# Masked attention's projection fused with the norm behind it, attention layers and expert biases reordered

## The chip, the cores and the metric

The kernel runs on one core of a Trainium2 chip. The metric is the device time of one execution in microseconds. Five engines run their own instruction queues and meet only at semaphores: TensorE (PE, matmuls and transposes into PSUM), VectorE (DVE), ScalarE (ACT), GpSimd (POOL) and SyncE (SP, which here only issues DMAs).

## The reference

512 tokens (8 batches of 64) of width 512 pass six layers, each added to x and each but the last behind a layer norm: attention over a context of 1601 rows; self-attention with 16 heads of 32 ("att0"); a mixture of 8 experts, top 2, with a shared expert; masked attention over the context; self-attention with value heads of 256 and leaky ReLU ("att1"); three blocks of quantized linears with LoRA. What the change touches, cut to its core:

```python
# att0 and att1 (per head; att1 bends qkv and the projection with leaky_relu)
attn = softmax(q @ k.T * scale);  x = x + (attn @ v) @ Wo + bo
# experts
for W1, B1, W2, B2, W3, B3, c in experts:          # c: the token's weight for this expert, or 0
    y += c[:, None] * ((silu(xt @ W1 + B1) * (xt @ W3 + B3)) @ W2 + B2)
z = silu(xt @ sw1 + sb1) * (xt @ sw3 + sb3) @ sw2 + sb2
# masked attention ends with its output projection; att1's norm follows
x = x + out @ wo_k + wo_b;  xn = (x - mean(x)) / sqrt(var(x) + 1e-5)
```

## The kernel before

Everything is fp32. A matmul of two fp32 matrices is split by `three`: each operand is a high part (fp32r, rounded by an ACT copy) and a low part (the difference, by DVE or POOL), and three products hi x hi, hi x lo, lo x hi are summed in PSUM. So each weight passes a load (SP), a high split (ACT) and a low split (POOL in the attentions, DVE in the experts) before PE may use it. Tokens go in four tiles of 128 (`NT`), features in four slices of 128 (`KT`). Orders are written out by hand per engine; each stage is a `Block`, and between two blocks all engines meet at a barrier, with some semaphores cleared.

`layernorm` (from line 77) is a block of its own: statistics of the four tiles, one root on ACT, four normalised tiles `xn`, then per tile four transposes on PE, a high copy on ACT and a low part on DVE, giving `xT_hi` and `xT_lo`. It takes `prefetch` (loads), `on_act` and `on_pool` of the stage behind it and runs them beside the norm.

`head_attention` (from line 383) is used twice: narrow (att0, heads of 32) and wide (att1, value heads of 256, `rectified`: queries, keys and values are bent by a scalar_tensor_tensor on DVE). Heads go in four groups of four (g = 0..3). Per group: `query_key(g)`, 24 matmuls of 512 columns into two banks, moved by ACT to `qk`; `scores(g)`, 64x64 matmuls (32 calls, 64 in the trace); `below_maximum` on DVE (maximum and subtraction, per half); `exps` on ACT; `to_shares` on DVE (sum, reciprocal, two multiplies per half) into `probs`; `turn(g)`, 16 transposes, moved by ACT to `pT`; `outputs(g)`; ACT and DVE split the result into `o_hi`, `o_lo`; `project(g)` sums into `ps_y`. Values: four tiles of 12 matmuls in att0, eight for each group in att1. `qk`, the raw and split q/k weights, `sc` and `probs` have one buffer each. PSUM has `ps_y` (four banks) and a ring of four banks `ps_r`; a list `order` gives each item its bank, and PE waits until the item that held the bank has been moved out. In the before kernel PE runs q(0), s(0), all values, q(1), and then for each group turn(g), scores(g+1), outputs(g), with projects and the next group's work behind. POOL makes the low parts of all weights (`wv_low`, `wo_low`, `qk_low`).

`experts` (from line 909) runs 19 units: four with the shared expert over the four token tiles and 15 with routed experts over gathered rows. A unit is up (w1, w3), silu, multiply, `turn_hidden`, down (w2). Each of the three products adds its bias by one more matmul, `biased` (L1476): a 128x128 pick matrix times the split biases. SP streams the weights through a ring of four raw buffers, 1024 KB each. In unit 0 DVE also works out who goes where: `choose_two`, and after `hidden(0)` `give_slots`, which ends in `slot_i`. PE is in the order up(0), the counts for the slots, turn_hidden(0), up(1), down(0), and so on.

`masked_context_attention` leaves its result in `ahead.q`; SP has loaded the projection's weights into `ahead.raw_w`. `project_attended` (L2039) is a block: ACT and DVE split both operands by slices k, DVE adds the bias to the four tiles of x (L2072), PE makes four groups of 12 matmuls (L2087), DVE adds each to x (L2076). After its barrier, `layernorm` "ln4" with att1's loads.

## Time and profile before

| | us |
|---|---|
| three timed runs, median (lowest, highest) | 1700.02 (1698.26, 1702.77) |
| the profiled execution, own time | 1702.87 |
| its span in the trace | 1701.1 |
| PE busy in the span | 1584.0 (93%) |
| DVE, ACT, POOL busy | 954.3, 670.4, 297.1 |
| mean granted clock of PE, share of full speed | 0.968 |

A busy time counts an engine's instructions without their waits. PE's matmuls overlap, so a 512-column matmul shown with 0.39 us starts 0.227 us after the one before it; starts are to be compared, not durations. A PE clock of 1.00 is 2.4 GHz; the other level is half of it. An idle time in square brackets stands before the instruction and names what ended it. Instruction names end in the line number of the kernel.

### The profile page before, as it was taken

How to read it: one execution, taken by the hardware profiler on the slowest of the kernel's cores; microseconds unless marked ns; L12 is line 12 of the kernel's file. 1: busy time of each engine (PE TensorE's matmuls, PEld its weight loads, DVE VectorE, ACT ScalarE, POOL GpSimd, SP SyncE). 2: the span in 40 equal slices, each digit the busy share in tenths (PEclk: the TensorE clock that was granted, in tenths of full speed). 3: DMA queues.
4: the chain of work that ended last, by engine and by line, in shares of the span. 5: the costliest groups of instructions: out<-in, count | busy, mean ns of one | idle time of the engine just before them, and what ended most of it. 6: DMA issues, size and time to landing. Idle time of an engine off the chain costs nothing. (4 is left out here: it accounts for less than half of the span.)

```text
span 1701.1 us, 31322 instructions
## 1 busy us (share of the span) xinstructions
PE 1584.0 (93%) x13067; PEld 1241.8 (73%) x13067; DVE 954.3 (56%) x1728; ACT 670.4 (39%) x1004; POOL 297.1 (17%) x221
## 2 busy tenths in 40 slices
PE   6997869999899999999999999999996899997898
PEld 3454758888768878788887878888875787785665
DVE  3233667888636556554655646455466845444765
ACT  2222344777414435233343533434334213212553
POOL 0002223345210000000000000000002424314552
PEclk9997989999999999999999999999997999999899
DMA  9975035999711303022130312204003221212530
GB/s 346 371 249 183 28 124 211 350 365 354 250 39 40 79 8 93 19 68 51 39 79 1 81 38 60 59 25 99 1 2 137 87 78 60 100 38 75 175 118 25
DMA packets 92169, 195.82 MB, mean 115 GB/s; under 512 B 11495, under 2 KB 46951, under 8 KB 83710
## 3 DMA queue, kind: packets, MB, share of 16 engines
q1 hardware_dynamic: 88990, 183.68, 33.1%
q0 software_dynamic: 3040, 10.15, 1.5%
q8 instruction: 104, 1.70, 0.4%
q14 instruction: 35, 0.29, 0.1%
HBM read 182.61 MB, written 11.20 MB: 114 GB/s over the span
## 5 line engine op out<-in xcount | busy, mean ns | idle before, releaser
L1817 DVE CUSTOM_DVE_ANT_0 ahead_pr<-cross_ps_s,ahead_mask 128x400 f32<-128x400 f32 (+2 forms) x256 | 134.5, 571 | 78.1 <-PE cross_ps_s L1949 77.7
L1938 PE MATMUL cross_ps_r<-ahead_wv_hi,ahead_T_hi 128*128 128x512 f32 (+1 forms) x416 | 171.3, 412 | 2.5 <-PEq L71 2.5
L1929 PE MATMUL cross_ps_r<-ahead_T_hi,ahead_wk_hi 128*128 128x400 f32 (+1 forms) x480 | 171.7, 358 | 0.0
L1929 PE MATMUL cross_ps_r<-ahead_T_lo,ahead_wk_hi 128*128 128x400 f32 (+1 forms) x480 | 166.1, 346 | 0.0
L1929 PE MATMUL cross_ps_r<-ahead_T_hi,ahead_wk_lo 128*128 128x400 f32 (+1 forms) x480 | 165.6, 345 | 0.0
L1938 PE MATMUL cross_ps_r<-ahead_wv_lo,ahead_T_hi 128*128 128x512 f32 (+1 forms) x416 | 165.0, 397 | 0.0
L1938 PE MATMUL cross_ps_r<-ahead_wv_hi,ahead_T_lo 128*128 128x512 f32 (+1 forms) x416 | 165.0, 397 | 0.0
L1730 ACT ACTIVATE ahead_keys<-cross_ps_r,ahead_bk 128x400 f32<-128x400 f32 (+1 forms) x120 | 71.5, 596 | 216.2 <-PE cross_ps_r L1929 216.0
L1807 DVE TENSOR_TENSOR ahead_vals<-cross_ps_r,ahead_bv 128x512 f32<-128x512 f32 (+1 forms) x104 | 71.7, 689 | 145.0 <-PE cross_ps_r L1938 142.1
L1749 ACT ACTIVATE ahead_pT<-cross_ps_r 128x512 f32<-128x512 f32 (+1 forms) x184 | 88.5, 514 | 161.5 <-PE cross_ps_r L1961 160.9
L2502 POOL TENSOR_SCALAR ahead_mask<-ahead_mask 128x1601 f32<-128x1601 int32 x8 | 18.1, 2268 | 702.5 <-DMA ahead_mask<-in_mask 680.9
L1736 ACT ACTIVATE ahead_pr<-ahead_pr,ahead_nmax 128x1601 f32<-128x1601 f32 x64 | 103.9, 1626 | 73.6 <-DVE ahead_nmax L1824 73.6
L1833 DVE SCALAR_TENSOR_TENSOR ahead_pr<-ahead_pr,ahead_rinv,ahead_gn 128x1601 f32<-128x1601 f32 x64 | 127.7, 1995 | 2.8
L1961 PE MATMUL cross_ps_r<-all_ident,ahead_pr 128*128 128x128 f32 (+1 forms) x832 | 116.2, 277 | 5.2 <-ACT ahead_keys L1730 3.3
L1028 DVE TENSOR_TENSOR moe_w_lo<-moe_raw,moe_w_hi 128x2048 fp32r<-128x2048 f32 (+1 forms) x49 | 109.7, 2241 | 13.6 <-ACT moe_w_hi L1019 13.3
L1961 PEld LDWEIGHTS cross_ps_r<-all_ident,ahead_pr 128*128 128x128 f32 (+1 forms) x832 | 94.3, 140 | 21.0 <-ACT ahead_keys L1730 5.0
L1929 PEld LDWEIGHTS cross_ps_r<-ahead_T_hi,ahead_wk_hi 128*128 128x128 f32 x480 | 90.3, 188 | 19.5 <-issue 13.1
L1938 PEld LDWEIGHTS cross_ps_r<-ahead_wv_hi,ahead_T_hi 128*128 128x128 f32 (+1 forms) x416 | 77.0, 185 | 30.8 <-issue 7.9
L1019 ACT ACTIVATE moe_w_hi<-moe_raw 128x2048 fp32r<-128x2048 f32 x48 | 91.6, 1914 | 15.5 <-DMA moe_raw<-in_w 8.5
L1938 PEld LDWEIGHTS cross_ps_r<-ahead_wv_hi,ahead_T_lo 128*128 128x128 f32 (+1 forms) x416 | 77.2, 186 | 20.2
L1929 PEld LDWEIGHTS cross_ps_r<-ahead_T_hi,ahead_wk_lo 128*128 128x128 f32 x480 | 90.5, 189 | 0.0
L1929 PEld LDWEIGHTS cross_ps_r<-ahead_T_lo,ahead_wk_hi 128*128 128x128 f32 x480 | 90.3, 188 | 0.3
(395 smaller groups left out, 3252.6 us busy)
## 6 DMA issues: line engine op xcount, KB each, us to landing
moe_raw<-in_w SPq DMA_DIRECT2D x48, 1024.0 KB, 7.2
ctx_raw_T<-in_ctxT SPq DMA_DIRECT2D x24, 1024.0 KB, 14.6
ahead_raw_T<-in_ctxT SPq DMA_DIRECT2D x43, 400.0 KB, 4.0
ctx_rows_first<-in_ctxN SPq DMA_DIRECT2D x8, 1024.0 KB, 10.2
att_raw_v<-in_a_wv SPq DMA_DIRECT2D x8, 1024.0 KB
att_raw_o<-in_a_wo SPq DMA_DIRECT2D x16, 512.0 KB, 4.3
ahead_raw_T<-in_ctxT SPq DMA_DIRECT2D x16, 402.0 KB, 6.8
ahead_mask<-in_mask SPq DMA_DIRECT2D x16, 400.2 KB, 5.2
```

The costliest lines, as they stand in the source:

```text
L1019: act.activation(w_hi[i][w % 2][:, :, :], raw[n % RAW][:, :, :], ACT.Copy).then_inc(w_hi_ready, 1)
L1028: return engine.tensor_tensor(w_lo[i][w % 2][:, ks, :], raw[n % RAW][:, ks, :], as_f32(w_hi[i][w % 2][:, ks, :]), ALU.subtract)
L1730: act.activation(keys_sb[:, a, chunk(c)], ps_r[:, bank_of["k", b, gg, c, a], 0:CHW[c]], ACT.Identity, bias=bk[:, 2 * gg + a:2 * gg + a + 1 ...
L1736: act.activation(pr[:, h, :], pr[:, h, :], ACT.Exp, bias=nmax[:, h:h + 1], accum_out=rsum[:, h:h + 1]).then_inc(exp_ready, 1)
L1749: act.activation(pT[0:JR[j0], n % SLOTS, u, 0:j1 - j0, :], ps_r[0:JR[j0], bank_of["t", b, gg, jg, u], 0:(j1 - j0) * P].rearrange("p (j q) ...
L1807: dve.tensor_tensor(vals_sb[0:r, j, :], ps_r[0:r, bank_of["v", b, j], :], bv[0:r, :], ALU.add).then_inc(v_ready, 1)
L1817: dve.tensor_tensor_reduce(pr[:, h, cols], ps_s[:, h, 0:CHV[c]], neg[:, cols], 1.0, LOW, ALU.add, ALU.max, cmax[:, h, c:c + 1]).then_inc(m ...
L1833: dve.scalar_tensor_tensor(out=pr[:, h, :], in0=pr[:, h, :], scalar=rinv[:, h:h + 1], in1=gn[:, :], op0=ALU.mult, op1=ALU.mult).then_inc(s ...
L1929: mm = pe.matmul(ps_r[:, at, 0:CHW[c]], w, t, start=(k == 0 and n == 0), stop=(k == KT - 1 and n == 2))
L1938: mm = pe.matmul(ps_r[0:r, at, :], t, w, start=(k == 0 and n == 0), stop=(k == KT - 1 and n == 2))
L1961: mm = pe.transpose(ps_r[0:JR[j], at, (j - j0) * P:(j - j0) * P + P], pr[:, u, j * P:j * P + JR[j]], ident[:, :])
L2502: pool.tensor_scalar(self.neg, self.mask[:, :], -1.0, 1.0e9, ALU.add, ALU.mult).then_inc(self.neg_ready, 1)
```

## The change

1. **head_attention, narrow.** Two buffers for the q/k weights, `qk`, `sc` and `probs` (`TWO = 2`); two q/k loads ahead. The two halves of the scores share one pair of banks, and both are awaited before the first maximum. The order of every engine is written out anew: values, scores, queries and projects of different groups alternate.
2. **head_attention, wide.** v(0,0) between q(0) and s(0); two of the eight first value tiles after turn(0); the last project of a group is held back and runs in two halves around the next group's scores; the split of the weights it frees moves behind it.
3. **experts.** The w2 bias of the routed units is no longer added there. `give_shares` makes a table of 9 columns (the token's weight for each expert, and 1 for the shared one); PE transposes it after turn_hidden(0), ACT and DVE split it into `share_T`, and one matmul in each of the four shared units adds all biases at once.
4. **project_attended and the norm.** One block, by tiles: add, statistics, root, normalise, transpose, split of tile t beside the projection of tile t + 2. Its split operands lie in att1's weight buffers, and att1's first weights (wqk, wv) are loaded and split in it.

The core of the diff:

```diff
 def head_attention(...):
+    TWO = 1 if wide else 2
-        for g in range(NG):     # narrow order of banks
-                order += ts + ss + [("o", g, 0)] + [("q", g + 2, i) for i in range(2) if g < NG - 2]
+            for kind, g in (("q", 0), ("v", 0), ("s", 0), ("q", 1), ("v", 1), ("s", 1), ("q", 2), ("t", 0), ("v", 2), ("s", 2), ("v", 3),
+                            ("q", 3), ("o", 0), ("t", 1), ("s", 3), ("o", 1), ("t", 2), ("o", 2), ("t", 3), ("o", 3)):
...
+        def prefetch(sp, small_free=None):
+            for g in range(TWO):
+                load_qk(sp, g)
+            if small_free is not None:
+                load_v(sp, 0)
+                small_free(sp)
+        def early_act(act):
+            split_qk(act, 0)
+            if wide:
+                split_v(act, 0)
         def early_pool(pool):
             pool.memset(probs[:, 0, :, :, :], 0.0).then_inc(zero_ready, 1)
             qk_low(pool, 0)
+            if not wide:
+                pool.memset(probs[:, 1, :, :, :], 0.0).then_inc(zero_ready, 1)
+        norm(prefetch, early_act, early_pool, *room)
...
         def _(pe):      # wide
                 query_key(0)
+                values(0, 0)
                 scores(0)
+                for n in range(1, VN - LATE):      # LATE = 2
+                    values(0, n)
                 for g in range(NG):
                     if not last:
                         query_key(g + 1)
                     turn(g)
+                    if g:
+                        project(g - 1, HG - 1, range(0, NT // 2))
+                    else:
+                        for n in range(VN - LATE, VN):
+                            values(0, n)
                     if not last:
                         scores(g + 1)
+                    if g:
+                        project(g - 1, HG - 1, range(NT // 2, NT))
                     for h in range(HG):
                         outputs(g, h)
...
 def experts(...):
+            def give_shares():
+                tt(slots[:, :, :], mine[:, 0, :, :], mine[:, 1, :, :], ALU.add)
+                dve.wait_ge(share_ready, 2)
+                dve.tensor_tensor(share[:, :, 0:NR], pr[:, :, :], slots[:, :, :], ALU.mult).then_inc(share_ready, 1)
...
-                biased(ps_y[:, u % 2, :], w, 2, u == 0 or u >= SHARED).then_inc(down_done, 1)
+                if u < SHARED:
+                    if u == 0:
+                        pe.wait_ge(share_T_ready, 2)
+                        pe.wait_ge(bias_ready, 3)
+                    mm = pe.matmul(ps_y[:, u % 2, :], share_T[:, u * P:u * P + P], bias[:, 2, :], start=False, stop=True)
+                mm.then_inc(down_done, 1)
...
                 turn_hidden(u)
+                if u == 0:
+                    pe.wait_ge(share_ready, 3)
+                    for t in range(NT):
+                        mm = pe.transpose(ps_w[0:NE, t * P:t * P + P], share[:, t, :], ident[:, :])
+                    mm.then_inc(share_turned, 1)
...
-def project_attended(nc, stage, x, att, raw, loaded, bias):
+def project_attended(nc, stage, x, att, raw, loaded, bias, xn, xT_hi, xT_lo, ident, prefetch, on_act, on_pool, a_hi, a_lo, w_hi, w_lo, bo):
         def _(sp):
-            sp.dma_start(bo[:, :], bias.to_broadcast([P, D])).then_inc(bo_loaded, 16)
+            sp.dma_start(bo, bias.to_broadcast([P, D])).then_inc(bo_loaded, 16)
+            prefetch(sp, lambda sp: sp.wait_ge(w_lo_ready, KT))
+        def _(pool):
+            pool.wait_ge(a_lo_ready, KT)
+            on_pool(pool)
```

ACT in att0. Before, from the first queries of the stage to the shares of group 1 (att_qk: queries and keys moved; att_sc: exponentials; att_pT: transposed shares; att_o_hi: outputs):

```order
32 L562 ACTIVATE att_qk<-att_ps_r,att_bqk_sb 128x512 x2
33 L498 ACTIVATE att_qk_hi<-att_raw_qk 128x1024
34 L568 ACT_TABLE_LOAD
35 L568 ACTIVATE att_sc<-att_sc 128x512 x2
36 L553 ACTIVATE att_wo_hi<-att_raw_o 128x512 x4
37 L562 ACTIVATE att_qk<-att_ps_r,att_bqk_sb 128x512 x2
38 L498 ACTIVATE att_qk_hi<-att_raw_qk 128x1024
39 L574 ACTIVATE att_pT<-att_ps_r 128x512 x4
40 L587 ACTIVATE att_o_hi<-att_ps_r 128x512
41 L568 ACTIVATE att_sc<-att_sc 128x512 x2
```

Now:

```order
33 L593 ACTIVATE att_qk<-att_ps_r,att_bqk_sb 128x512 x2
34 L514 ACTIVATE att_qk_hi<-att_raw_qk 128x1024
35 L584 ACTIVATE att_wo_hi<-att_raw_o 128x512 x4
36 L599 ACT_TABLE_LOAD
37 L599 ACTIVATE att_sc<-att_sc 128x512 x2
38 L593 ACTIVATE att_qk<-att_ps_r,att_bqk_sb 128x512 x2
39 L514 ACTIVATE att_qk_hi<-att_raw_qk 128x1024
40 L599 ACTIVATE att_sc<-att_sc 128x512 x2
41 L593 ACTIVATE att_qk<-att_ps_r,att_bqk_sb 128x512 x2
42 L605 ACTIVATE att_pT<-att_ps_r 128x512 x4
43 L599 ACTIVATE att_sc<-att_sc 128x512 x2
```

Moved: the exponentials of groups 1 and 2 come before the shares of group 0 and the outputs of group 0 later than both; the q/k weights of groups 2 and 3 are split before them too.

PE in att0, before, at the turn of group 0 and what follows it (L829 turn, L810 scores, L852 outputs, L798 the first of 24 query and key matmuls):

```order
138 L829 MATMUL att_ps_r<-all_ident,att_probs 128x128 x16
139 L810 MATMUL att_ps_r<-att_qk 64x64 x32
140 L852 MATMUL att_ps_r<-att_pT,att_v 32x128 x16
141 L798 MATMUL att_ps_r<-second_xT_hi,att_qk_hi 128x512
142 L798 MATMUL att_ps_r<-second_xT_lo,att_qk_hi 128x512
```

Now, from the same place (L898 turn, L890 values, L879 scores, L862 queries and keys), one line of each group of wide matmuls:

```order
139 L898 MATMUL att_ps_r<-all_ident,att_probs 128x128 x16
140 L890 MATMUL att_ps_r<-att_wv_hi,second_xT_hi 128x512
...
152 L879 MATMUL att_ps_r<-att_qk 64x64 x32
153 L890 MATMUL att_ps_r<-att_wv_hi,second_xT_hi 128x512
...
165 L862 MATMUL att_ps_r<-second_xT_hi,att_qk_hi 128x512
...
189 L921 MATMUL att_ps_r<-att_pT,att_v 32x128 x16
190 L898 MATMUL att_ps_r<-all_ident,att_probs 128x128 x16
191 L879 MATMUL att_ps_r<-att_qk 64x64 x32
192 L935 MATMUL att_ps_y<-att_wo_hi,att_o_hi 128x512
```

Moved: a value tile or a query group stands on both sides of the scores, and the outputs of group 0 come after the queries of group 3.

DVE in the experts, unit 0, before, from the end of give_slots (moe_slot_i) on:

```order
148 L1356 CAST moe_slot_i<-moe_slot_of 128x8
149 L1288 TENSOR_TENSOR moe_hT_lo<-moe_ps_h,moe_hT_hi 128x512
150 L1379 TENSOR_TENSOR moe_bias<-moe_xs,moe_bias 9x512
151 L1028 TENSOR_TENSOR moe_w_lo_0<-moe_raw_1168,moe_w_hi_0 128x2048
152 L1279 TENSOR_TENSOR moe_h<-moe_ps_u,moe_gated 128x512
```

Now, from the same place:

```order
150 L1459 CAST moe_slot_i<-moe_slot_of 128x8
151 L1371 TENSOR_TENSOR moe_slots<-moe_mine 128x32
152 L1487 TENSOR_TENSOR moe_share<-moe_pr,moe_slots 128x4x8
153 L1391 TENSOR_TENSOR moe_hT_lo<-moe_ps_h,moe_hT_hi 128x512
154 L1482 TENSOR_TENSOR moe_bias<-moe_xs,moe_bias 9x512
155 L1497 CAST moe_bias<-moe_bias 9x512
156 L1120 TENSOR_TENSOR moe_w_lo_0<-moe_raw_1168,moe_w_hi_0 128x2048
157 L1492 TENSOR_TENSOR moe_share_T<-moe_ps_w,moe_share_T 9x512
```

New are the two steps behind moe_slot_i, for the second of which PE waits ahead of up(1), the copy into moe_bias and the subtraction into moe_share_T.

DVE in the projection and the norm, before, from the bias adds to the last low part:

```order
1162 L2072 TENSOR_TENSOR all_x<-all_x,po_bo 128x512 x4
1163 L2076 TENSOR_TENSOR all_x<-all_x,po_ps 128x512 x4
1164 L2041 UNCONDITIONAL_BRANCH
1165 L106 UNCONDITIONAL_BRANCH
1166 L111 BN_STATS ln_stats<-all_x 128x6 x4
1167 L114 BN_AGGR ln_mv<-ln_stats 128x2 x4
1168 L116 TENSOR_SCALAR ln_var<-ln_mv 128x4
1169 L118 RECIPROCAL ln_rstd<-ln_std 128x4
1170 L121 TENSOR_SCALAR last_xn<-all_x,ln_mv,ln_rstd 128x512 x4
1171 L127 TENSOR_TENSOR last_xT_lo<-ln_turned,last_xT_hi 128x4x128 x4
```

Now, for tiles 1 and 2:

```order
1177 L2232 BN_AGGR po_mv<-po_stats 128x2
1178 L2234 TENSOR_SCALAR po_var<-po_mv 128x1
1179 L2238 RECIPROCAL po_rstd<-po_std 128x1
1180 L2240 TENSOR_SCALAR last_xn<-all_x,po_mv,po_rstd 128x512
1181 L2226 TENSOR_TENSOR all_x<-all_x,po_ps 128x512
1182 L2230 BN_STATS po_stats<-all_x 128x6
1183 L2232 BN_AGGR po_mv<-po_stats 128x2
1184 L2234 TENSOR_SCALAR po_var<-po_mv 128x1
1185 L2244 TENSOR_TENSOR last_xT_lo<-po_turned,last_xT_hi 128x4x128
1186 L2238 RECIPROCAL po_rstd<-po_std 128x1
1187 L2240 TENSOR_SCALAR last_xn<-all_x,po_mv,po_rstd 128x512
```

Moved: each tile's statistics, reciprocal and xn stand right behind its add, and the low part of tile 0 between the variance and the xn of tile 2.

## Rows read from the trace of the kernel before

**Rows 1.** Busy time by stretch: start:end length, each engine's busy us (instructions), PE clock, DMA.

```profile
152.57:234.61 82.04, 70.20 (x640) 56.45 (x640) 40.21 (x63) 28.39 (x45) 18.45 (x8) 0.88 0.31 115
260.71:438.04 177.33, 177.11 (x835) 144.43 (x834) 144.24 (x140) 119.76 (x112) 80.01 (x87) 1.00 0.85 316
1302.98:1563.22 260.24, 244.59 (x2208) 198.07 (x2208) 129.74 (x161) 70.30 (x92) 92.56 (x32) 0.94 0.24 80
1410.12:1425.45 15.33, 12.19 (x170) 10.15 (x168) 10.24 (x10) 7.50 (x11) 8.45 (x3) 0.78 0.26 95
1473.38:1489.21 15.83, 12.53 (x169) 10.33 (x167) 10.70 (x11) 6.55 (x10) 7.98 (x2) 0.78 0.27 93
```

**Rows 2.** Idle time of PE before att_ps_r in att0, by what ended it: us, times.

```profile
  ACT att_pT L574: 4.3, 5
  DVE att_sc L686: 4.1, 4
```

**Rows 3.** PE in order of time, att0: start, us, instruction, count, [idle before].

```profile
213.49 1.91 PE L829 MATMUL att_ps_r<-all_ident,att_probs 128*128 128x128 f32 x16
215.90 1.09 PE L810 MATMUL att_ps_r<-att_qk 32*64 32x64 f32 x64 [0.51 <-ACT att_pT L574]
...
230.22 0.80 PE L866 MATMUL att_ps_y<-att_wo_hi,att_o_hi 128*128 128x512 f32 x1 [1.43 <-DVE att_o_lo L728]
```

**Rows 4.** PE in order of time, att0: wide matmuls at either clock.

```profile
153.14 0.63 PE L798 MATMUL att_ps_r<-second_xT_lo,att_qk_hi 128*128 128x512 f32 x1
153.56 0.63 PE L798 MATMUL att_ps_r<-second_xT_hi,att_qk_lo 128*128 128x512 f32 x1
...
158.88 0.39 PE L798 MATMUL att_ps_r<-second_xT_lo,att_qk_hi 128*128 128x512 f32 x1
159.11 0.39 PE L798 MATMUL att_ps_r<-second_xT_hi,att_qk_lo 128*128 128x512 f32 x1
```

**Rows 5.** DVE and POOL in order of time, att1's head.

```profile
1317.12 1.40 DVE L701 TENSOR_TENSOR att_probs<-att_sc,att_rinv 64x512 f32<-64x512 f32 x2
...
1319.51 4.45 DVE L701 TENSOR_TENSOR att_probs<-att_sc,att_rinv 64x512 f32<-64x512 f32 x1
...
1312.99 2.35 POOL L502 TENSOR_TENSOR att_qk_lo<-att_raw_qk,att_qk_hi 128x1024 fp32r<-128x1024 f32 x1 [3.49 <-ACT att_qk_hi L498]
1318.79 4.62 POOL L637 TENSOR_TENSOR att_wv_lo<-att_raw_v,att_wv_hi 128x2048 fp32r<-128x2048 f32 x1 [3.45 <-ACT att_wv_hi L547]
...
1331.55 4.38 DVE L670 SCALAR_TENSOR_TENSOR att_v<-att_v 128x512 f32<-128x512 f32 x1
```

**Rows 6.** PE and DVE in order of time, experts, unit 0.

```profile
260.32 0.63 PE L1499 MATMUL moe_ps_h<-all_ident,moe_h 128*128 128x128 f32 x4
260.71 0.47 PE L1493 MATMUL moe_ps_u<-moe_w_hi,second_xT_hi 128*128 128x512 f32 x1
...
262.85 0.17 DVE L1356 CAST moe_slot_i<-moe_slot_of 128x8 int32<-128x8 f32 x1
```

**Rows 7.** Busy time in a stretch of the routed units.

```profile
335.00:345.00 10.00, 10.00 (x50) 8.10 (x49) 8.83 (x7) 7.41 (x7) 4.94 (x7) 1.00 1.00 388
```

**Rows 8.** Waits in the routed units: us in total, times, longest.

```profile
ACT moe_w_hi L1019 <- DMA moe_raw<-in_w: 8.5, 11, 1.5
```

**Rows 9.** DVE in order of time, projection and norm.

```profile
1290.40 0.69 DVE L2076 TENSOR_TENSOR all_x<-all_x,po_ps 128x512 f32<-128x512 f32 x1 [2.03 <-PE po_ps L2087]
...
1299.60 2.61 DVE L127 TENSOR_TENSOR last_xT_lo<-ln_turned,last_xT_hi 128x512 fp32r<-128x512 f32 x4
```

**Rows 10.** PE in order of time, att1: head, then both inner boundaries.

```profile
1353.19 0.69 PE L843 MATMUL att_ps_r<-att_pT,att_v 64*64 64x64 f32 x11 [3.00 <-issue]
...
1414.11 1.61 PE L810 MATMUL att_ps_r<-att_qk 32*64 32x64 f32 x64 [2.08 <-DVE att_qk L670]
1416.79 1.99 PE L843 MATMUL att_ps_r<-att_pT,att_v 64*64 64x64 f32 x64 [1.06 <-DVE att_sc L686]
...
1479.64 1.99 PE L843 MATMUL att_ps_r<-att_pT,att_v 64*64 64x64 f32 x64 [1.21 <-DVE att_sc L686]
```

More of the change, by code:

```diff
@@ L854, in outputs, with project @@
                 mm.then_inc(o_done, 1)
-            def project(g, n):
+            def project(g, n, tiles=range(NT)):
                 i = ON * g + n
@@ L860, in project @@
                 first, last = i == 0, i == ON * NG - 1
-                for t in range(NT):
+                for t in tiles:
                     tok = slice(t * P, t * P + P)
@@ L868, in project @@
                         mm.then_inc(y_done, 1)
-                if not last:
+                if not last and tiles[-1] == NT - 1:
                     mm.then_inc(o_used, 1)
-            query_key(0)
-            scores(0)
-            for n in range(VN):
-                values(0, n)
-            if not wide:
-                query_key(1)
-            for g in range(NG):
-                last = g == NG - 1
-                if wide:
+            if wide:
+                query_key(0)
+                values(0, 0)
+                scores(0)
+                for n in range(1, VN - LATE):
+                    values(0, n)
+                for g in range(NG):
+                    last = g == NG - 1
                     if not last:
@@ L892, in _ @@
                             values(g + 1, 2 * h + 1)
-                    project(g, HG - 1)
-                else:
                     if last:
-                        project(g - 1, 0)
-                    turn(g)
-                    if not last:
-                        scores(g + 1)
-                    outputs(g, 0)
-                    if g < NG - 2:
-                        query_key(g + 2)
-                    if g and not last:
-                        project(g - 1, 0)
-                    if last:
-                        project(g, 0)
+                        project(g, HG - 1)
+            else:
+                query_key(0)
+                values(0, 0)
+                scores(0)
+                query_key(1)
+                values(0, 1)
+                scores(1)
+                query_key(2)
+                turn(0)
+                values(0, 2)
+                scores(2)
+                values(0, 3)
+                query_key(3)
+                outputs(0, 0)
+                turn(1)
+                scores(3)
+                project(0, 0)
+                outputs(1, 0)
+                turn(2)
+                project(1, 0)
+                outputs(2, 0)
+                turn(3)
+                project(2, 0)
+                outputs(3, 0)
+                project(3, 0)
 def experts(nc, stage, norm, x, rows, xT_hi, xT_lo, ident, to_slots, zeroed, raw, w_loaded, before, gate, w1, w3, w2, b1, b3, b2, ahead):
@@ L2088, in _, with turn @@
                 mm.then_inc(done, 1)
+            def turn(t):
+                pe.wait_ge(xn_ready, t + 1)
+                for k in range(KT):
+                    mm = pe.transpose(turned[:, t, k, :], xn[:, t, k * P:k * P + P], ident[:, :])
+                mm.then_inc(turned_ready, 1)
+            project(0)
+            project(1)
+            project(2)
+            turn(0)
+            project(3)
+            turn(1)
+            turn(2)
+            turn(3)
 def quantized_blocks(nc, stage, norm, x, h, hT_hi, hT_lo, ident, ahead, codes, scales, la, lb, bias, gamma, beta, store):
@@ L2603, in first_from_codes @@
                     pool.tensor_tensor(w[:, k, :], w[:, k, :], scale0[:, k, :], ALU.mult).then_inc(w_scaled, 1)
[L2605 removed]
+            head_attention(nc, "att1", lambda *beside: project_attended(nc, "po", x, ahead.q, ahead.raw_w, wo_loaded, a["bo"],
+                                                                        xn, xT_hi, xT_lo, ident, *beside),
                            x, xn, xT_hi, xT_lo, ident, a["a1_wqk"], a["a1_wv"], a["a1_wo"], a["a1_bqk"],
```

371 lines of the change are left out of this document (242 added, 129 removed).

## The prediction

> **What bounds the kernel now.** I read the table by stage first: TensorE (PE) carries this kernel, so only a stage in which it idles, or in which its granted clock falls, has time to give. The stages that the diff touches differ in that [rows 1]. The first attention ("att0") takes 82.04 us with PE busy 70.20 and a granted clock of 0.88. The experts take 177.33 us, PE busy 177.11, clock 1.00: nothing idles. The second attention ("att1") takes 260.24 us, PE busy 244.59, clock 0.94. Then I read who ends the idle time: in att0 the softmax chain, 4.3 us on ScalarE's (ACT) moves of the transposed shares and 4.1 us on VectorE's (DVE) subtraction [rows 2]. Third, the price of the clock: 512-column matmuls start every 0.43 us at the low level (1.2 GHz) and every 0.227 us at the high one (2.4 GHz) [rows 4]. After a wait near 2 us, or two waits with short work between, the low level holds for some microseconds, so a gap costs its length and then 0.2 us for each of 6 to 12 matmuls.
>
> **att0: 12.1 us less.** PE's content is not changed: 192 wide matmuls x 0.227 = 43.6, four turns near 1.8, four score and four output groups near 1.06 [rows 3] make 59.3 us. So 82.0 - 59.3 = 22.7 us are gaps and low clock. With two q/k buffers and the values spread out, every score group is followed by 2.7 to 5.5 us of independent matmuls, and the chain behind it (four DVE steps of 0.7, two exponentials, about 2.4 per half for the shares) lies under them. What stays: 12 matmuls at the low level at the start (2.4); the last outputs-to-project wait, 1.43 us [rows 3], with 1.4 of clock; and one new wait. q(2) needs the bank of v(1), which DVE adds behind the shares of group 0. POOL then does four wo_low and two qk_low, and DVE waits for them (next part), so I put that wait at 2.2 and its clock at 1.6; 1.6 more for small waits on banks. Kept: 10.6, stage 69.9, gain 12.1. Bounds: nothing but start and end kept, 14; every wait on POOL doubled, with a clock fall each, 8.5. The second memset of shares (1.8 us of POOL) lies under the norm's DVE work.
>
> **The POOL block.** An att_probs multiply of DVE takes 0.7 us alone (1.40 for two) and 4.45 beside a POOL subtraction that began 0.7 us earlier; the leaky bend of att_v takes 4.38 beside the next one: both end with it [rows 5]. Steps that read PSUM keep 0.7. So SBUF-to-SBUF steps of DVE wait for POOL's instruction, and where POOL's splits fall decides the loss.
>
> **Experts: 3.1 us more.** The bias of w2 for the routed units is replaced by shares x biases inside the four shared units: 15 matmuls fewer, 15 x 0.227 = 3.4 us off a PE that never idles. But PE now waits for the shares right after the first turn_hidden, ahead of up(1), with all later PE work behind it. Before, up(1) starts at 260.71; the turn's four are over at 260.95, and DVE ends give_slots at 263.02 [rows 6]. Two more small steps (0.2 each with a hand-over) make 263.4. PE idles 2.5 us, does four transposes (0.6) and, as after the 2.08 us gaps of att1, falls to the low clock: 10 x 0.2 = 2.0. Together 5.1 to 5.2. Of the 3.4 I count 2.1, because the loads are close behind: the stage moves 388 GB/s at a DMA share of 1.00 in one window, and ACT already waits 8.5 us in eleven times for raw weights [rows 7, 8]. Bounds: +0.5 (clock holds, all 3.4 returned: 3.1 - 3.4 is even a little below nothing) and +6. The other added steps (two copies of 0.6 on ACT, two of 0.7 on DVE, the POOL memset) lie under up(1) and low(0,2). The Trainium skill ("DMA: Bandwidth & Descriptors", Specifications) gives about 358 GB/s as the limit of HBM for one core; by it the bias matmuls would give back nothing and the sum would be 2.1 us worse. The window at 388 does not agree with that.
>
> **Projection and norm in one block: 3.2 us less.** The splits and matmuls ahead are unchanged. Before, the last add to x is at 1290.40 for 0.69, a barrier and the norm's block follow, and the last low half ends at 1299.60 + 2.61 = 1302.21 [rows 9]. After, DVE runs tile by tile: add 0.69, statistics 0.65, two small ones 0.4, reciprocal 0.2, xn 0.5, low half 0.69, hand-overs: 3.25 a tile, plus 0.44 twice for the root on ACT: 13.9 us from the end of the bias adds. PE's project(0) is done before the bias adds and never bounds. With the adds ending at 1283.4 this gives 1297.3, 4.9 us earlier. But POOL's qk_low(0), 2.4 us, now falls on those adds: it starts at 1280.4 + 1.8 of memset = 1282.2, so the last one or two wait until 1284.6, giving 1299.7. I take 1299.0, a gain of 3.2; bounds 1.5 and 4.9. The loads ahead (SP issues wqk and wv at block start, small ones after w_lo) land by 1283; ACT's splits of them (3.0 us) and the root's table load (1.28) end near 1286, when the first root is wanted. If that is late by 1 us, the 1.5 covers it. No row shows an add beside a memset; were it blocked too, the adds would end 1.2 us later, within the bounds. The Trainium skill ("SBUF — State Buffer", Who interferes with whom) says that a two-input DVE instruction contends with a POOL one that reads SBUF, not with one that only writes it; by it this 1.2 is nothing. PE still starts q(0) at the low clock, as now.
>
> **att1: 11.2 us less.** Two inner boundaries (turn, scores, first outputs, 24 value matmuls) take 15.33 and 15.83 us at a clock of 0.78 [rows 1]. Their content at the high clock is 1.8 + 1.06 + 1.1 + 5.45 = 9.4. After, half of the held project (12 matmuls, 2.8 us) covers the 2.08 us wait for the queries, and the other half the 1.06 and 1.21 us wait for the subtraction [rows 10]. Its matmuls exist before too, so the gain is 5.9 + 6.4 = 12.3; I count 11.9. The last boundary saves its 0.48: +0.5. The head I put at -1.2. Counted from q(0): before, first outputs at +46.2. After, v(0,0) follows q(0) and hides the bend, but the second half of the scores needs v(0,0)'s bank, and v(0,1) the first half's. DVE's bend of v(0,0) is blocked by POOL's qk_low(1) until +12.4 [rows 5], maximum and subtraction end at +14.4, so PE waits 2.2 and loses 1.6 of clock; five value tiles end at +29.7, q(1) at +35.2. Values 1 to 5 were added late (shares blocked by wv_low(1) and two wo_low until +26, one bend by wv_low(2) until +35), so turn(0) ends at +39; v6, v7 at +44.4; scores at +45.9; the subtraction has no project behind it here, so outputs start at +47.4. The 3.00 us in which PE waited for nothing visible (53 of 64 output matmuls in) I leave as it is [rows 10]. Bounds of the head: no block, 39 us, +7; one more POOL split (4.6) in the way, -5.8. The later split_o order and its loads have over 5 us of slack, also at the end, where the codes are loaded 4 us later than now and are still there when POOL wants them.
>
> **Sum.** 12.1 + 3.2 + 11.2 - 3.1 = 23.4 us. The profiled execution took 1702.87 us, 1.77 around its span; it lies 2.85 above the median. 1700.02 - 23.4 = 1676.6, say 1677.
>
> **Rivals.** (A) As above, 1670 to 1684: 0.46. (B) POOL's blocks hardly bite, clock and DMA hold: 14 + 4.5 + 17 - 0.5 = 35, 1665. For it: the order puts PE work under every chain. Against: 4.45 and 4.38 us for 0.7 us steps. 0.20. (C) Blocks and clock falls come back elsewhere: 8.5 + 1.5 + 6 - 6 = 10, 1690. For it: four PSUM banks in one ring, so each wait passes on to the next item. 0.24. (D) Slower: the experts' loads become the bound. A routed unit loads three raw weights of 1024 KB and moves two row tiles of some 260 KB, 3.7 MB in about 9.9 us; if the shorter unit leaves the ring of four raw buffers late by more than the 1 us that ACT now waits, each of some 11 routed units gets a PE gap of 1.4 us and a clock fall of 1.6: 33 us, 1710. Against: at a DMA share of 1.00 PE is busy for all 10.00 us of the window [rows 7]. 0.05. (E) The waits only move, because DVE and ACT's order is what binds: 1700. Against: both are under 60% busy in att0 [rows 1]. 0.05.
>
> **Numbers.** Range 1664 to 1692: A, three quarters of B, most of C, 0.8 in all. Faster by over 0.3% (5 us, about what a measurement of this kernel can tell from no change) means below 1694.9: A, B and nearly all of C, 0.88; within 0.3%, 0.06; slower, 0.06.
>
> **What would show it.** att0 near 70 us, clock above 0.95. A PE gap of 2 to 3 us after the first turn_hidden, low clock behind it, and routed units near 9.7 us instead of 9.9. DVE's last xT_lo some 24 us after the first po split instead of 27. No PE wait on scores or outputs at the inner boundaries of att1, but one of about 2 us before v(0,1). It would be wrong if routed units show PE waits on weights, or if the att1 head is over 50 us.

## The result and the profile after

The changed kernel takes 1689.22 us (median of five runs, 1686.51 to 1691.51) against 1700.48 before (five runs, 1698.26 to 1705.90). The ratio is 0.9934 with a 95% interval of 0.9916 to 0.9952: faster by 11.3 us, between 8 and 14. The forecast was 1677, a gain of 23. The time lies inside the range, but at less than half of the gain.

The profiled execution spans 1688.6 us, 12.5 less than before. One profile per kernel is thin for single stages, so the table takes the means of all profiles in which a stage's code was the same: those of the kernel before, of the changed kernel, and of the experiments that leave the stage alone. Each length runs from the last matmul of one stage to the first or last of another.

| stretch | before | changed | difference | forecast |
|---|---|---|---|---|
| context attention's end to att0's end | 94.2 (94.0 to 94.5, three) | 88.8 (88.2 to 89.2, seven) | -5.4 | -12.1 |
| experts, first to last matmul | 237.0 (235.1 to 238.1, five) | 240.5 (237.3 to 244.1, eight) | +3.5 | +3.1 |
| cross attention's end to att1's first matmul | 28.9 (28.84 to 28.88, three) | 26.0 (25.8 to 26.2, nine) | -2.9 | -3.2 |
| att1 | 258.9 (260.24, 257.49) | 248.6 (248.1 to 249.6, six) | -10.3 | -11.2 |
| att1's end to the last matmul | 133.9 (133.2, 134.1, 134.3) | 135.0 (134.5 to 136.5, twelve) | +1.1 | 0 |

The sum is -14.0, at the upper end of the interval of the timed runs. The biggest miss is att0; the last row was not in the sum at all.

Busy time of the changed kernel in att0, att1 and att1's inner boundaries, to set beside [rows 1] (start:end length, busy us of PE, its weight loads, DVE, ACT, POOL, then PE clock, DMA share, GB/s). A boundary holds here also the held project, 5.9 us of PE (its halves take 2.94 and 2.98):

```profile
155.02:229.74 74.72, 66.38 (x640) 52.55 (x640) 41.43 (x63) 29.07 (x45) 17.50 (x8) 0.93 0.31 117
1299.98:1548.97 248.99, 238.53 (x2208) 190.82 (x2208) 128.76 (x161) 68.90 (x91) 92.88 (x32) 0.98 0.25 83
1402.84:1418.31 15.47, 15.47 (x194) 12.37 (x192) 7.63 (x11) 8.57 (x12) 8.16 (x3) 1.00 0.15 60
1460.99:1476.45 15.46, 15.46 (x193) 12.36 (x191) 7.62 (x11) 7.62 (x11) 6.99 (x2) 1.00 0.17 68
```

The boundaries are full, at full clock. att0 is not: PE in order of time there shows one big wait.

```profile
182.81 0.77 PE L862 MATMUL att_ps_r<-second_xT_hi,att_qk_hi 128*128 128x512 f32 x1 [5.46 <-DVE att_v L755]
183.37 0.63 PE L862 MATMUL att_ps_r<-second_xT_lo,att_qk_hi 128*128 128x512 f32 x1
183.80 0.63 PE L862 MATMUL att_ps_r<-second_xT_hi,att_qk_lo 128*128 128x512 f32 x1
```

This is the wait forecast before q(2), put at 2.2 us. Behind it the matmuls start 0.43 us apart, the low level. Its chain is read backwards through DVE and ACT. DVE, from the subtraction of group 0 to the add for which PE waits:

```profile
168.89 0.69 DVE L727 TENSOR_TENSOR att_sc<-att_ps_r,att_smax 128x512 f32<-128x512 f32 x1
174.10 0.69 DVE L734 TENSOR_REDUCE att_rsum<-att_sc 128x8 f32<-128x512 f32 x1 [4.52 <-ACT att_sc L599]
174.82 0.20 DVE L736 RECIPROCAL att_rinv<-att_rsum 128x8 f32<-128x8 f32 x1
175.06 3.42 DVE L743 TENSOR_TENSOR att_probs<-att_sc,att_rinv 64x512 f32<-64x512 f32 x2
...
179.46 2.48 DVE L743 TENSOR_TENSOR att_probs<-att_sc,att_rinv 64x512 f32<-64x512 f32 x2
181.97 0.69 DVE L755 TENSOR_TENSOR att_v<-att_ps_r,att_bv_sb 128x512 f32<-128x512 f32 x1
```

ACT in the same time:

```profile
168.98 1.06 ACT L514 ACTIVATE att_qk_hi<-att_raw_qk 128x1024 fp32r<-128x1024 f32 x1 [5.61 <-DMA att_raw_qk<-in_a_wqk]
169.94 2.18 ACT L584 ACTIVATE att_wo_hi<-att_raw_o 128x512 fp32r<-128x512 f32 x4
172.14 1.28 ACT L599 ACT_TABLE_LOAD   x1
173.43 1.16 ACT L599 ACTIVATE att_sc<-att_sc 128x512 f32<-128x512 f32 x2
```

The first half of the scores is subtracted at 168.25 and the second at 169.58, and the first exponential starts at 173.43, 5.2 us behind the one and 3.9 behind the other. ACT stands before a split that waits for its load, then does that split, four more, and the table load. The two pairs of multiplies take 3.42 and 2.48 us instead of 1.40 each, beside POOL. So two causes offer themselves, and the experiments ask how much each weighs.

### The profile page after: what moved, and what is told of

It is laid out like the page before. It is cut to its first block and busy times, and to the rows that moved or that the text cites. A ratio compares the mean times of both kernels' runs of the same rounds, so it can differ in the third digit from the quotient of the medians.

```text
span 1688.6 us, 31251 instructions
## 1 busy us (share of the span) xinstructions
PE 1574.1 (93%) x13056; PEld 1230.2 (73%) x13056; DVE 957.0 (57%) x1738; ACT 673.0 (40%) x1009; POOL 301.1 (18%) x224
## 5 line engine op out<-in xcount | busy, mean ns | idle before, releaser
L1949 DVE CUSTOM_DVE_ANT_0 ahead_pr<-cross_ps_s,ahead_mask 128x400 f32<-128x400 f32 (+2 forms) x256 | 134.5, 570 | 78.9 <-PE cross_ps_s L2081 78.5
```

The source lines that it names most:

```text
L1949: dve.tensor_tensor_reduce(pr[:, h, cols], ps_s[:, h, 0:CHV[c]], neg[:, cols], 1.0, LOW, ALU.add, ALU.max, cmax[:, h, c:c + 1]).then_inc(m ...
```

## The experiments

9 and 11 start from the kernel before, all others from the changed kernel; 11 has no edit, 12 has five and 13 six, each of the rest has one. "Stage" is the stretch of the table. 2, 3, 6, 7, 8, 10 and 11 are one execution each, so their stages are to be set against the ranges in the table.

**1. att0: exponentials ahead of the weight splits.**

```diff
                 queries_keys(0)
+                exps(0)
                 split_qk(act, 2)
                 for n in range(OS):
                     split_o(n)
-                exps(0)
                 queries_keys(1)
```

> The changed kernel with one edit: in att0 ACT does the exponentials of group 0 ahead of the split of the third q/k weight and the four splits of the output weights. Theory: PE's wait of 5.46 us before the queries of group 2 is so long because the first exponential starts 3.9 us after its input is there (it is queued behind a split that waits for its load, four more splits and the table load) and the steps of DVE behind it then meet POOL's subtractions. Expected: first exponential within 0.5 us of its input, the wait falls to under 1.5 us, the stage from 74.7 to 69 to 70.5 us. Rival: POOL's subtractions alone hold DVE, wherever the exponentials are; the wait stays over 3 us and the stage over 72.

Measured: 1680.23 us (four runs, 1676.07 to 1683.57), ratio to before 0.9883 (0.9866 to 0.9901). The stage falls from 88.8 to 82.0 us, att0 itself from 74.7 to 67.98, below the 69 to 70.5 expected. ACT there, then PE at q(2), then the second pair of DVE's multiplies:

```profile
167.11 0.63 ACT L599 ACTIVATE att_sc<-att_sc 128x512 f32<-128x512 f32 x1 [3.62 <-DVE att_sc L727]
168.43 0.63 ACT L599 ACTIVATE att_sc<-att_sc 128x512 f32<-128x512 f32 x1 [0.69 <-DVE att_sc L727]
168.97 1.04 ACT L514 ACTIVATE att_qk_hi<-att_raw_qk 128x1024 fp32r<-128x1024 f32 x1
```

```profile
176.05 0.47 PE L862 MATMUL att_ps_r<-second_xT_hi,att_qk_hi 128*128 128x512 f32 x1 [0.66 <-DVE att_v L755]
```

```profile
171.66 3.52 DVE L743 TENSOR_TENSOR att_probs<-att_sc,att_rinv 64x512 f32<-64x512 f32 x2
```

Verdict: the ACT order was the cause. POOL still holds two pairs of multiplies (3.52 us and, in group 1, 3.02), but that now lies under other work, all but 0.66 us. The stage is where the prediction's sum had put it (94.5 - 12.1 = 82.4), but by two misses that cancel: att0 takes 1.9 us less than the 69.9 of the prediction, and the norm ahead of it 1.6 us more than before, which the prediction had as unchanged (experiment 3).

**2. att0: the second value's add first.** DVE does `values(0, 1)` ahead of `to_shares(0)`.

> The changed kernel with one edit: in att0 DVE adds the bias of the second value tile ahead of the shares of group 0. Theory: the four PSUM banks form a ring, so the wait only passes on: none before the queries of group 2, but 3 to 5 us before the turn of group 0, whose bank is held by the scores of group 1, and the stage stays within 1.5 us of 74.7. Rival: the order on DVE was the whole cause; the wait goes, nothing takes its place, and the stage falls to about 68 to 69 us.

Measured: stage 86.9 us, in between. No wait before q(2), but this one before the turn of group 0:

```profile
184.74 3.06 PE L898 MATMUL att_ps_r<-all_ident,att_probs 128*128 128x128 f32 x16 [3.04 <-DVE att_sc L727]
```

More than half of the wait passed on through the ring of banks; 1.9 us of the stage were gained, slightly more than the 1.5 that the theory allowed.

**3. att0: the second memset out of the norm.** The memset moves from `early_pool` to the start of att0's POOL block.

> The changed kernel with one edit: the second memset of att0's shares (1.80 us of POOL) runs at the start of att0's own block instead of beside the norm ahead of it. Theory: the fourth xn of the norm (a tensor_scalar from SBUF to SBUF) is held by that memset; without it PE's wait before the last four transposes falls from 2.33 to about 0.6 us and att0's first matmul comes 1.7 us sooner after the last add of the stage ahead (13.4 us instead of 15.1 from the norm's first statistics' predecessor, as in the kernel before). Rival: what holds it is the q/k subtraction of POOL or the longer ACT queue; then the wait of 2.33 stays. The att0 stage itself (74.7 us) does not change by either.

Measured: the wait inside the norm goes from 2.33 to 0.59 us and the four xn take 3.96 instead of 5.69. DVE and POOL in the norm ahead of att0 in the changed kernel, then DVE in the experiment:

```profile
146.02 5.69 DVE L121 TENSOR_SCALAR second_rows<-all_x,ln_mv,ln_rstd 128x512 f32<-128x512 f32 x4
147.19 2.50 POOL L518 TENSOR_TENSOR att_qk_lo<-att_raw_qk,att_qk_hi 128x1024 fp32r<-128x1024 f32 x1 [2.21 <-ACT att_qk_hi L514]
149.63 1.80 POOL L540 MEMSET att_probs<- 128x2048 f32 x1
```

```profile
144.32 3.96 DVE L121 TENSOR_SCALAR second_rows<-all_x,ln_mv,ln_rstd 128x512 f32<-128x512 f32 x4
```

So the memset does hold a DVE step, on top of the q/k subtraction ahead of it, which the rival named. With the same code in experiment 4, the q/k weight landed later and the subtraction began only behind the start of the fourth xn; all four took 1.91 us, neither of the two held them, and the memset ran beside nothing that it could hold:

```profile
145.70 1.91 DVE L121 TENSOR_SCALAR second_rows<-all_x,ln_mv,ln_rstd 128x512 f32<-128x512 f32 x4
147.27 2.57 POOL L518 TENSOR_TENSOR att_qk_lo<-att_raw_qk,att_qk_hi 128x1024 fp32r<-128x1024 f32 x1 [2.61 <-ACT att_qk_hi L514]
```

The stage of this experiment hardly moves, 88.6 against 88.8: att0 begins 1.7 us sooner and is 1.4 us longer (76.14). The wait before q(2) is the same, 5.49 us. What is longer is the low clock: q(0) takes 8.43 us and q(2) 7.81, 16.2 together, where the seven profiles with this code unedited have 14.0 to 15.7. One profile does not say whether that is scatter. In experiments 12 and 13, where att0 has this edit and that of experiment 1, the stage is 80.8 and 80.2 us, against the 82.0 of experiment 1 alone; so there 1.2 to 1.8 us do arrive.

**4. Experts: the shares turned behind up(1).** The wait and the four transposes of PE move behind `up(u + 1)`, and `shares_high` and `shares_low` into unit 1.

> The changed kernel with one edit: PE transposes the table of shares behind up(1) instead of ahead of it, and the two copies of ACT and the subtraction of DVE follow it there. Theory: PE's wait of 2.42 us and the low clock behind it go, up(1) ends 4.8 us earlier after turn_hidden(0); but the units behind are so close to their loads and to the gather of their rows that not more than half of it is left at the end of the routed units (stage of the experts 1 to 2.5 us shorter than in the changed kernel). Rival: the loads don't bound, all 4.8 us arrive at the first matmul of the cross attention.

PE after turn_hidden(0) in the changed kernel, whose low-clock matmuls follow the transposes:

```profile
259.06 1.02 PE L1682 MATMUL moe_ps_w<-all_ident,moe_share 128*9 128x128 f32 x4 [2.42 <-DVE moe_share L1487]
259.73 0.77 PE L1614 MATMUL moe_ps_u<-moe_w_hi,second_xT_hi 128*128 128x512 f32 x1
260.30 0.63 PE L1614 MATMUL moe_ps_u<-moe_w_lo,second_xT_hi 128*128 128x512 f32 x1
```

Measured: 1683.84 us (1680.70 to 1686.16), ratio to before 0.9892 (0.9873 to 0.9911), 5.4 us under the changed kernel's median. No wait before up(1), which runs at full clock. The stage is 237.2 us, 3.3 under the mean of 240.5, but the unedited code has given 237.3 too, so the stage alone proves little. The place itself scatters less: from turn_hidden(0) to turn_hidden(1) PE needs 9.5 us in all five profiles of the old experts, 14.0 in six and 15.1 and 15.2 in two of the new ones (mean 14.3), and 10.6 here and in experiment 12. So 3.7 us are won there. By the medians more came through than the theory's upper end of 2.5 us; whether it was less than the rival's 4.8, they leave open.

**5. The old experts in the changed kernel.**

> The changed kernel with the experts of the kernel before (bias of w2 added in every unit, no table of shares). Theory: the new experts cost 4 to 6 us net (gap 2.4, transposes 0.7, clock 2.4, waits for gathered rows, against 3.4 of matmuls saved), so the stage is 235 to 237 us and the median 1683 to 1685. Rival: what the profile showed there was mostly the scatter of one execution; then the stage is 238 to 241 and the median within 2 us of 1689.2.

Measured: 1684.76 us (1681.47 to 1687.57), ratio to before 0.9906 (0.9884 to 0.9927), stage 236.7. The new experts cost about 4 us by the stages (240.5 - 236.7) and by the medians (4.5), as the theory had it.

**6. Projection: the value split behind the roots.** `early_act` splits only the q/k weight; `split_v(act, 0)` stands at the start of att1's block.

> The changed kernel with one edit: ACT splits att1's first value weight at the start of att1's own block instead of in the projection's block ahead of the first root. Theory: DVE's wait of 2.61 us for the first root is the wait of ACT for that load (1.47) and its split (1.92); it falls under 0.5 us and the time from the end of the cross attention to att1's first matmul from 26.2 to about 23.9 us, with att1's stage within 1 us of 249.0, since the split (1.9) and POOL's subtraction behind it (4.6) lie under the queries of group 0 (8.5). Rival: the value weights are late for v(0,0) or for POOL's row of subtractions, and att1's stage gets 1.5 us or more longer.

ACT ahead of the first root in the changed kernel, and the reciprocal that waits for it:

```profile
1283.69 1.92 ACT L525 ACTIVATE att_wv_hi<-att_raw_v 128x2048 fp32r<-128x2048 f32 x1 [1.47 <-DMA att_raw_v<-in_a_wv]
1285.63 1.28 ACT L2205 ACT_TABLE_LOAD   x1
1286.93 0.20 ACT L2205 ACTIVATE po_std<-po_var 128x1 f32<-128x1 f32 x1
```

```profile
1287.16 0.16 DVE L2238 RECIPROCAL po_rstd<-po_std 128x1 f32<-128x1 f32 x1 [2.61 <-ACT po_std L2205]
```

Measured: from the cross attention's end to att1 23.88 us, 2.1 under the mean of the others; att1 247.92, not longer. The theory holds.

**7. att1: the bias load behind the value load.** SP issues `load_bv(g + 1)` behind `load_v(2g + 3)`.

> The changed kernel with one edit: in att1 SP issues the load of the value biases of the next group behind the loads of the second value weight instead of ahead of it. Theory: PE's wait of 2.80 us for the first outputs' low parts (and part of the waits of 1.40 and 0.99 around it) comes from ACT, which stands before them at the split of value weight 3; that weight's load is queued on SP behind the bias load, which waits for all eight value tiles of group 0. Expected: the wait of 2.80 goes, att1's stage from 249.0 to 245 to 246.5 us. Rival: the load is late for another reason (its buffer, which frees only behind POOL's subtraction), and the stage stays within 1 us of 249.

SP's waits in att1's head, changed kernel (us in total, times, longest), then what ACT waited for there, then PE:

```profile
SPq L489 <- DVE att_v L755: 22.0, 1, 22.0
```

```profile
ACT att_wv_hi L525 <- DMA att_raw_v<-in_a_wv: 13.9, 1, 13.9
```

```profile
1347.54 1.16 PE L912 MATMUL att_ps_r<-att_pT,att_v 64*64 64x64 f32 x64 [1.40 <-DVE att_sc L727]
1357.48 1.99 PE L912 MATMUL att_ps_r<-att_pT,att_v 64*64 64x64 f32 x64 [2.80 <-DVE att_o_lo L767]
```

Measured: att1 in 242.79 us, 5.8 less, below the expected 245 to 246.5; the wait of 2.80 is gone. The bias load waits 22 us for the last value tile, the value load stands behind it, ACT's split behind that, and behind the split the outputs that PE needs moved.

**8. att1: the project not held back.** PE alone: `project(g, HG - 1)` at the end of its group again.

> The changed kernel with one edit, in att1 on PE alone: the last project of each group is not held back but runs where it stood before, ahead of the next queries. Theory: it is the held project that covers the waits for the queries (2.08) and for the subtraction (1.06, 1.21) and keeps the clock up; without it both inner boundaries take 5 to 6 us more each, and att1's stage goes from 249.0 to 259 to 261 us. Rival: the gain came from the order of splits and loads on ACT, POOL and SP, which stays changed here; then the stage stays under 253.

Measured: att1 in 251.42 us, 2.8 more than the mean of 248.6. The theory's 259 to 261 did not come, and the rival is right. PE at the first inner boundary, with no cover at all:

```profile
1402.05 1.91 PE L898 MATMUL att_ps_r<-all_ident,att_probs 128*128 128x128 f32 x16
...
1404.06 0.69 PE L879 MATMUL att_ps_r<-att_qk 32*64 32x64 f32 x32
1405.03 0.69 PE L879 MATMUL att_ps_r<-att_qk 32*64 32x64 f32 x32 [0.28 <-ACT att_pT L605]
1406.33 1.16 PE L912 MATMUL att_ps_r<-att_pT,att_v 64*64 64x64 f32 x64 [0.60 <-DVE att_sc L727]
```

The 2.08 us wait for the queries is not there. In the kernel before, the same place on DVE, POOL and ACT shows why it was:

```profile
1411.05 3.02 DVE L670 SCALAR_TENSOR_TENSOR att_qk<-att_qk 128x512 f32<-128x512 f32 x1 [1.94 <-ACT att_qk L562]
```

```profile
1406.08 2.41 POOL L641 TENSOR_TENSOR att_wo_lo<-att_raw_o,att_wo_hi 128x1024 fp32r<-128x1024 f32 x1 [8.64 <-ACT att_wo_hi L553]
1408.45 5.06 POOL L637 TENSOR_TENSOR att_wv_lo<-att_raw_v,att_wv_hi 128x2048 fp32r<-128x2048 f32 x1
```

```profile
1404.94 1.06 ACT L553 ACTIVATE att_wo_hi<-att_raw_o 128x1024 fp32r<-128x1024 f32 x1 [9.98 <-PE att_ps_y L866]
```

The split of weight 4g+5 waits for the project of the group, POOL's two subtractions follow it, and the second falls on the bend: 3.02 us for a 0.69 us step.

**9. The kernel before, with that split, its subtraction and its load moved and nothing else.**

```diff
# ACT (and likewise POOL's wo_low)
                     outputs(g, 0)
+                    if g:
+                        split_o(HG * g + 1)
...
                         split_o(HG * g + 4)
-                        split_o(HG * g + 5)
# SP
-                    load_o(sp, HG * g + 3)
                     load_v(sp, 2 * g + 3)
+                    load_o(sp, HG * g + 3)
```

> The kernel before with one part of the change, in att1: the split of output weight 4g+5 (ACT) and its subtraction (POOL) move behind the first outputs of the next group, and its load behind that of the value weight, as in the changed kernel; PE's order stays the old one, nothing is held back. Theory, formed after the run in which the held project was undone and only 2.4 us came back: what removed the wait of 2.08 us for the bent queries at the inner boundaries is this move, since before it the split waits for the project, pushes POOL's two subtractions (2.41 and 5.06 us) onto the bend of the second queries and makes its 0.69 us 3.02. Expected: bend at 0.69, wait under 0.7 us, both boundaries 4 to 6 us shorter, att1's stage from 257.5 to 260.2 down to 249 to 252, median 1692 to 1695. Rival (the prediction's): only independent PE work between turn and scores covers the wait; the stage stays at 256 or more and the median within 2 us of 1700.5.

Measured: 1691.30 us (1687.79 to 1693.11) against 1701.0, ratio 0.9934 (0.9917 to 0.9950); att1 in 250.61 us, 8.3 under 258.9. DVE and PE at the first inner boundary:

```profile
1407.65 0.69 DVE L672 SCALAR_TENSOR_TENSOR att_qk<-att_qk 128x512 f32<-128x512 f32 x1 [1.95 <-ACT att_qk L562]
```

```profile
1408.74 0.69 PE L812 MATMUL att_ps_r<-att_qk 32*64 32x64 f32 x32
1409.71 0.69 PE L812 MATMUL att_ps_r<-att_qk 32*64 32x64 f32 x32 [0.28 <-ACT att_pT L574]
```

One moved split, with its subtraction and its load, gives 9.7 us by the medians, nearly the 11.3 of the whole change, and the two intervals overlap almost wholly. How the gain divides among the three moves was not tested.

**10. att1: v(0,0) behind the scores again.**

> The changed kernel with one edit, in att1: the first value tile stands behind the scores of group 0 again (on PE, on DVE and in the list of banks). By the prediction's reading of the head (PE waits for a bank behind v(0,0), whose bend POOL holds) the first outputs come 1.0 to 1.5 us sooner, at +46.2 instead of +47.6 after the first query matmul, and the stage is about 1 us shorter than 249.0. Rival: v(0,0) hides the wait for the bent queries (1.50 us) and its clock fall, and undoing it costs 1 to 3 us.

Measured: first outputs at +46.2 us instead of +47.6 after the first query matmul, as expected, and att1 in 247.44, 1.2 under the mean and 0.7 under the lowest of the six. So v(0,0) ahead of the scores costs about 1 us rather than gaining, as far as one profile shows.

**11. The kernel before once more.**

> The kernel before once more, for a second profile of it. Two stages that the diff barely touches are asked about. The quantized stage took 133.24 us from the last projection matmul to the last matmul before and 134.5 to 134.9 in seven of the eight profiles with the new att1 (135.9 in the eighth), by one more fall of the clock. Theory A: that is a steady effect of the phase in which the stage begins; it is 133.2 here again. Theory B: it is scatter, and 134.5 or more can be seen here. The experts' stage was 235.05: A steady old version gives 234 to 237 again.

Measured: 134.13 us in the quantized stage, between the two theories, with one fall of the clock more than in the first profile (and 134.3 in experiment 9, with the same falls); experts 238.1, just outside the 234 to 237. att1 took 257.49: the 3.00 us in which PE waited for nothing visible [rows 10] were not there, but a wait of 1.95 for a value tile twelve us later was.

**12. Five edits together** (1, 3, 4, 6 and 7), and **13. the same with the old experts**.

> The changed kernel with five edits at once: att0's second memset in its own block, att0's first exponentials ahead of the weight splits, the transposes of the shares behind up(1), the first value split of att1 behind the roots, and the load of the value biases behind that of the value weight. If the terms add up (6.9 measured for the exponentials, 3.9 for the shares, and 0.3, 2.4 and 2.8 expected of the others) the median is 16 us under the changed kernel's 1689.2, about 1673, and clearly under the 1680.2 of the exponentials alone. Rival: the edits free time that the loads of the experts take back; then it stays over 1677.

> The five edits together (1665.9 us), but with the experts of the kernel before. Theory: with its wait covered, the table of shares takes 15 matmuls (3.4 us) off PE, but the stage is bound close to its loads, so it gives back nearly nothing: experts' stage within 1.5 us of 236.0, median within 2 us of 1665.9. Rival: the new experts, covered, are worth their matmuls, and this kernel is 2.5 us or more slower.

Measured: 1665.85 us (five runs, 1664.09 to 1669.22), ratio to before 0.9794 (0.9777 to 0.9811), 23.4 under the changed kernel, more than the 16 expected: the stages are 80.8, 236.0, 23.5 and 243.0. With the old experts 1668.40 (1664.73 to 1669.37), ratio 0.9805 (0.9771 to 0.9840), experts 237.5: 2.5 us more in the median and 1.5 in the stage, but the single runs overlap, so what the table of shares is worth once its wait is covered stays open between nothing and some 3 us.

## Why the prediction was right or wrong

**att0 (12.1 forecast, 5.4 measured): the step that failed.** "I put that wait at 2.2 and its clock at 1.6": the wait for the bank of v(1) was found, but sized wrongly. It measured 5.46, with 1.7 of clock (7.24 us for 24 matmuls instead of 5.53 in experiment 1). The prediction looked behind DVE's shares for POOL and not ahead of them for ACT. The order of ACT in the part on the change has the q/k split and four `wo_hi` splits ahead of the exponentials, and the split waits for a load. Experiment 1 gives it back, and shows that the 2.2 put on POOL was too much by itself: with ACT's order mended, 0.66 is left although POOL still holds the multiplies. That the stage then meets the forecast is in part luck. Of the 9.4 us between the forecast 23.4 and the table's 14.0, att0 and its norm have 6.7. A second step failed too: that the second memset "lies under the norm's DVE work" (xn 5.69 instead of 3.95 us). It makes the norm 1.6 us longer, put at nothing in the sum; the edit of experiment 3 gave 0.2 us of the stage by itself and 1.2 to 1.8 with experiment 1. Smaller: the scores, now both halves in one pair of banks, take 1.48 us a group instead of 1.06 to 1.1, some 1.6 us that were in no term but "small waits on banks"; why, no run shows.

**The POOL block** was read rightly, and in att1 it decides more than the prediction gave it. The four bias adds of the projection, two inputs each, took 2.49 us with the first three beside a memset, and 2.50 in the kernel before with none:

```profile
1279.87 1.81 POOL L537 MEMSET att_probs<- 128x2048 f32 x1 [104.96 <-DVE att_wv_lo L2249]
1280.34 2.49 DVE L2254 TENSOR_TENSOR all_x<-all_x,att_qk 128x512 f32<-128x512 f32 x4
```

That agrees with the rule of the Trainium skill that the prediction cites ("SBUF — State Buffer", Who interferes with whom). The xn are tensor_scalar steps from SBUF to SBUF. The same section of the Trainium skill says of DVE instructions in a mode that uses both port pairs, which tensor_scalar can enter, that whoever issues first has the shared pair for the whole instruction. Both orders in experiment 3 agree: the fourth xn took 4.32 us where POOL had begun 0.2 us before it, and 0.54 us where it began 0.2 us before POOL.

**Experts (+3.1 forecast, +3.5 measured): right in the mechanism, near in the sizes.** In the profiled execution: wait 2.42 (2.5), transposes 0.7 (0.6), clock: up(1) takes 2.4 us longer than before (2.0). The mean of the eight profiles is a cost of 4.8 from turn_hidden(0) to turn_hidden(1) (14.3 - 9.5), where the prediction had 5.1. So of the 3.4 us of bias matmuls 4.8 - 3.5 = 1.3 came back, not 2.1. A routed unit takes 9.66 us in most of these profiles instead of 9.90, but some wait for gathered rows: 0.54, 0.61 and 1.52 us in the profiled execution, where before only 0.21. Rival D did not come: no PE wait on weights. The window of 10 us at 388 GB/s is also thin ground for setting aside the limit of about 358 that the prediction cites from the Trainium skill ("DMA: Bandwidth & Descriptors", Specifications): from 300 to 400 us, all routed units, the kernel before moves 357 GB/s at a DMA share of 0.95.

**Projection and norm (3.2 forecast, 2.9 measured): right size, wrong cause.** The bias adds were through at 1282.8; POOL's subtraction began at 1282.3, behind the start of the last of them, and held none. The loss sits in the root, which the prediction had wanted near 1286: it was wanted at 1284.6 and came at 1287.1, behind a load and a split that have time until att1 (experiment 6).

**att1 (11.2 forecast, 10.3 measured): right sum, wrong mechanism for most of it.** That half of the held project "covers the 2.08 us wait for the queries" is true of the changed order, but the wait had gone already. Experiments 8 and 9: the moved split, with its subtraction and load, takes 8.3 us off by itself, the hold some 2.8 on top. The prediction had called this "the later split_o order" and looked only whether it had slack, although [rows 5] showed what a subtraction does to a bend. The head was right to 0.2 us: outputs at +47.6 (47.4), the wait before v(0,1) 1.77 (2.2). Not foreseen was the load order behind it (experiment 7, 5.8 us).

**The quantized stage** was taken as unchanged. Its norm is 0.2 us longer in nearly all profiles with the new att1 (never less), and the stage 1.1 us on the mean. What the other 0.9 hangs on is not settled: with the old att1 the three profiles have 133.2, 134.1 and 134.3, the last two with one clock fall more, and the twelve others 134.5 to 136.5. It may be scatter.

Of the signs named, those of att1, of the experts' wait and of the shorter routed units came, as did that of the low half (from ACT's first split at 1274.85 to 1299.14 are 24.3 us, for 24). Att0's 70 us at a clock over 0.95 did not: 74.7 at 0.93.

## What to carry to other kernels

When a wait in an in-order chain is sized, walk the queue of every engine in it, ahead of the step as well as behind: what stands before it may wait for a load that nobody in the chain needs. Where VectorE and GpSimd share work on SBUF, the order of GpSimd's long subtractions is a lever of its own, and moving one can be worth more than rearranging the matmuls. And test a part alone before believing its story: here the sum of a stage was near for the wrong reason. Where a stage scatters by more than the term in question, measure the few matmuls around the edit instead of the stage.

## What the runs showed of the hardware

- A memset of POOL (1.80 us) held a tensor_scalar of VectorE from SBUF to SBUF (5.69 against 3.96 us for four), and did not hold a tensor_tensor add (2.49 for four, 2.50 without it).
- Which of the two engines began first decided it: four such tensor_scalar took 1.91 us when POOL's subtraction began 0.2 us behind the last of them, 3.96 when it began 0.3 us ahead of it.
- A gain in one place need not reach the stage in one profile: 1.7 us taken out of the norm gave 0.2, the rest went into longer stretches at the low clock.
- The experts' stage, with the same code, took 237.3 to 244.1 us in eight executions: a single profile could not have sized a term of 4 us there.
